# A graph network on one Trainium2 core: every fourth weighted one-hot of the relation stage made by ScalarE in three steps instead of by VectorE in one

## The chip, the cores and the metric

The kernel is one program on 1 core of one Trainium2 chip. Time is device microseconds (us) of one execution. Before the change it takes 2428.3 us, the median of 3 runs (2426.51 to 2430.05). Engines are named as in the profile: PE is TensorE (PEld its weight loads), DVE is VectorE, ACT is ScalarE, POOL is GpSimd, SP is SyncE.

## What is computed

A network of four blocks over 3125 nodes with 256 features and 53125 edges sorted by destination. Only the third block matters here; the others are graph convolutions, a mixture of experts and a routed feed-forward layer.

```
all_msg = einsum('nf,rfo->rno', h, weight)            # 16 relations, h = layernorm(x)
gate    = sigmoid(einsum('nf,rf->rn', h, gate_weight)[rel_type, src])
msg     = all_msg[rel_type, src] * norm * gate
x       = x + relu(segment_sum(msg, dst))
```

## The kernel before, in words

**The relation stage.** The sums are taken before the weights are applied. The edges are cut into 416 blocks of 128 (SUBS), four blocks make a quad. For each block POOL gathers the 128 source rows and their 16 gates by an indirect DMA (L559) into a ring of four quads. DVE works out the edges' values, gate times edge weight, four blocks at a time in four small steps (`value_step`, L1576). For every block t a matrix `spots` of 128 edges by 192 columns (16 relations by a window of 12 destinations) is made: it holds the edge's value in the column of its relation and destination, and zero elsewhere. This is the weighted one-hot. DVE makes it with one instruction, `spot(t)` at L1573: is iota equal to `rel_key`, times `value`. There are eight buffers of it (MBUF), so `spot(t)` waits until block t-8 has been multiplied.

**PE's order.** PE's instructions are written out in one sequence. Step t is the products of block t (`sub_products`, L892, four instructions), and after it up to two products of a finished tile (`tile_product`, L875, four instructions). There are 25 tiles of 128 nodes. Tile k can be multiplied once the block `last_sub(k)` = 17(k+1)+3 is in, call it L. Its 32 products stand in steps L+4 to L+19. Step L+20 has a block's products alone, and step L+21 begins the next tile. After the tiles 5, 10, 15 and 20 the column sums of the last five normalised tiles are put in at the end of step L+19 (`mean_products`, L866, 20 instructions of one column).

**DVE's order.** DVE's step t adds the products of block t to the sums in SBUF (`add_sums`, L1602), does one value step for the quad two ahead, makes `spot(t + 4)`, and at fixed distances behind the last block of a tile takes out the tile's rows (L1614, at L+21), their moments (L1619, at L+22) and, for every fifth tile, variance (at L+23), one over the deviation (at L+25) and five normalised rows (L1633, at L+26 to L+30).

**ACT's order.** ACT first zeroes the sums of tiles 0 to 2 and then, for each tile k, zeroes the room that tile k leaves, for tile k+3 (`zero_sums`, L1111): it waits for the last product of tile k. After every fifth tile it takes a square root (`ln_sqrt`, L1007) and copies five rows (L1180). Nothing in ACT's sequence says at which block these stand: each waits for its own semaphore.

**The first stages.** DVE works out tables for the edges in a serial chain (L1286 to L1376), `rel_key` among them at L1328 and L1330. ACT makes in the first layer a plain one-hot in two steps, Abs (L1033) and Relu (L1036), from a table `minus_src`; the change does with `minus_key` what these do.

Of the kernel before, what the change touches and what calls it, by code (L numbers as in the profile page):

```python
# [10 lines left out]
ACT = mybir.ActivationFunctionType  # L11
# [3 lines left out]
P = 128  # L15
# [4 lines left out]
TILES = -(-N_NODES // P)  # L20
ROWS = TILES * P
TAIL = N_NODES - (TILES - 1) * P
CHUNK = 5
# [8 lines left out]
RELS = 16  # L32
# [19 lines left out]
SUBS = GROUPS * GE  # L52
# [26 lines left out]
HELD = 3  # L79
HW = HELD * P + WIN  # L80
MW = RELS * WIN
MBUF = 8
# [3 lines left out]
def last_sub(tile):  # L86
    return min(17 * (tile + 1) + 3, SUBS - 1)
# [36 lines left out]
def _build(nc, a, out, ctx):  # L124
    def sb(name, shape, dt=F32):
        return ctx.enter_context(nc.sbuf_tensor(name, shape, dt))

    def sem(name):
        return ctx.enter_context(nc.semaphore(name))
# [10 lines left out]
    hau = sb("hau", [P, HPART + 10240])  # L140
    ha = hau[:, 0:HPART]
    union = hau[:, HPART:]
# [31 lines left out]
    dst_hot = hau[:, at:at + P]  # L174
    rel_value = hau[:, at + P:at + P + RELS]
    dst_rel = hau[:, at + P + RELS:at + P + RELS + SUBS]

    hh = union[:, 0:5120].rearrange("p (s m n) -> p s m n", s=2, m=FT)
    gw = union[:, 0:1536].rearrange("p (l k f) -> p l k f", l=3, k=HALVES)
# [4 lines left out]
    made = union[:, 3072:7168]  # L184
    src1h = made[:, 0:512].bitcast(BF16).rearrange("p (s j w) -> p s j w", s=KBUF, j=2)
    key1h = made[:, 512:2512].bitcast(BF16).rearrange("p (s t w b) -> p s t w b", s=KBUF, t=TILES, b=2)
    off_src = made[:, 2512:2768].rearrange("p (s w) -> p s w", s=2)
    iota_key = made[:, 2912:3212].bitcast(FP16).rearrange("p (t w b) -> p t w b", t=TILES, b=2)
    keytab = made[:, 3212:3420].bitcast(FP16)
# [44 lines left out]
    idx_src = sb("idx_src", [P, SUBS], I32)  # L234
    relc = sb("relc", [P, SUBS])
    rel_key = sb("rel_key", [P, SUBS])
    value = sb("value", [P, SUBS])
    iota_rel = sb("iota_rel", [P, RELS])
    iota_spot = sb("iota_spot", [P, MW])
# [1 line left out]
    held_tab = sb("held_tab", [1, SUBS], I32)  # L241
    off_tab = sb("off_tab", [1, 2 * Q0[STRIPS]], I32)
    pair_tab = sb("pair_tab", [1, SUBS // 2], I32)
    minus_src = sb("minus_src", [P, SUBS])
    gstat = sb("gstat", [P, 2, GE])
    npass_f = sb("npass_f", [P, 4])
    npass = sb("npass", [P, 2], I32)
# [48 lines left out]
        sem(n) for n in ("first_row", "hi_done", "r1_done", "mid_done", "lo_done"))  # L296
    zeroed, src_1h, key_1h, pair_mm, added = (sem(n) for n in ("zeroed", "src_1h", "key_1h", "pair_mm", "added"))
    cleared = sem("cleared")
    src_act, off_steps = sem("src_act"), sem("off_steps")
    stored = [sem("stored0"), sem("stored1")]  # L300
    loaded = [sem("loaded0"), sem("loaded1")]
# [278 lines left out]
    def _(pe):  # L580
# [304 lines left out]
        def sub_products(t):  # L885
            q = t // 4
            if t % 4 == 0:
                pe.wait_ge(gathered[q % SLOTS], 64 * (q // SLOTS + 1))
            pe.wait_ge(spot_made, t + 1)
            pe.wait_ge(sub_done, 4 * SLOTS + t - 3)  # L890
            for h in range(HALVES):
                mm = pe.matmul(ps[:, t % 4, h * MW:(h + 1) * MW], ring[:, q % SLOTS, t % 4, h * P:(h + 1) * P],  # L892
                               spots[:, t % MBUF, :], start=True, stop=True)
            mm.then_inc(sub_mm, 1)
# [106 lines left out]
    def _(act):  # L1001
# [3 lines left out]
        def ln_sqrt(i, c):  # L1005
            act.wait_ge(ln_var[i], c + 1)
            act.activation(rstd[:, :], rstd[:, :], ACT.Sqrt).then_inc(ln_sd[i], 1)  # L1007
# [99 lines left out]
        def zero_sums(tile):  # L1107
            if tile >= HELD:
                act.wait_ge(tile_mm, tile - HELD + 1)
            p0 = tile % HELD * P  # L1110
            act.activation(sums[:, :, p0:p0 + P], zeros, ACT.Copy).then_inc(sums_zero, 1)  # L1111
# [56 lines left out]
        act.activation(sums[:, :, HELD * P:HW], zeros[:, :, 0:WIN], ACT.Copy).then_inc(pads_zero, 1)  # L1168
        for tile in range(HELD):
            zero_sums(tile)  # L1170
        for tile in range(TILES):
            if tile + HELD < TILES:
                zero_sums(tile + HELD)
            if tile % CHUNK == CHUNK - 1:
                c = tile // CHUNK
                ln_sqrt(3, c)
                for u in range(CHUNK):
                    k = c * CHUNK + u
                    act.wait_ge(ln_row[3], k + 1)
                    act.activation(xn[:, k, :], rows[:, u, :], ACT.Copy).then_inc(rows_copied, 1)  # L1180
        act.activation(spare[:, 0:1], zero_f[:, 0:1], ACT.Exp)

        def turn_back(lo, hi):
# [35 lines left out]
    def _(v):  # L1219
# [87 lines left out]
        for c in range(STRIPS):  # L1307
# [19 lines left out]
        once.done(v.tensor_copy(relc[:, :].rearrange("p (g j) -> p g j", j=GE), column(2)))  # L1327
        once.done(v.scalar_tensor_tensor(out=rel_key[:, :], in0=relc[:, :], scalar=float(WIN), in1=dst_flat,  # L1328
                                         op0=ALU.mult, op1=ALU.add))
        v.tensor_tensor(rel_key[:, :], rel_key[:, :], base_t, ALU.subtract)  # L1330

        place = tmpc[0:1, :, :]
        once.done(v.tensor_scalar(place[:, 0, :], base_t[0:1, :], float(HELD * P), -float(HELD * P), ALU.is_ge,
# [236 lines left out]
        def spot(t):  # L1570
            if t >= MBUF:
                v.wait_ge(sub_mm, t - MBUF + 1)
            v.tensor_scalar(spots[:, t % MBUF, :], iota_spot[:, :], rel_key[:, t:t + 1], value[:, t:t + 1],  # L1573
                            ALU.is_equal, ALU.mult).then_inc(spot_made, 1)
# [107 lines left out]
        with v.If_eq(v.to_reg(narrow), 1):  # L1682
            steps = Steps(v, back_steps)
            for q in range(2):
                for step in range(4):
                    value_step(q, step)
            values_ready(0)
            for t in range(4):
                spot(t)
            for t in range(SUBS):  # L1690
                if t % 8 == 0:
                    _, places = nc.values_load_multi_w_load_instructions(
                        held_tab[0:1, t:t + 8], engines=DVE, min_val=0, max_val=HELD * P,
                        skip_runtime_bounds_check_because="clamped to the tiles held when the table is made")
                tile = (t + 4) // 17
                if t == 17 * tile - 4 and tile < TILES or t == 0:
                    v.wait_ge(sums_zero, tile + 1)
                add_sums(t, places[t % 8])
                if t // 4 + 2 < QUADS:
                    value_step(t // 4 + 2, t % 4)  # L1700
                if t + 4 < SUBS:
                    if t % 4 == 0:
                        values_ready(t // 4 + 1)
                    spot(t + 4)
                for tile in range(TILES):
                    back = t - last_sub(tile)
                    if back == 0 and tile and tile % HELD == 0:
                        fold(tile)
                    if back == 21:
                        tile_rows(tile)  # L1710
                    if back == 22:
                        tile_moments(tile)
                    if tile % CHUNK == CHUNK - 1:
                        c = tile // CHUNK
                        if back == 23:
                            chunk_variance(steps, c)
                        elif back == 25:
                            one_over_sd(steps, 3, c)
                        elif 26 <= back < 26 + CHUNK:
                            chunk_row(c, back - 26)  # L1720
            for tile in range(TILES):
                if last_sub(tile) + 21 >= SUBS:
                    tile_rows(tile)
                if last_sub(tile) + 22 >= SUBS:
                    tile_moments(tile)
            chunk_variance(steps, CHUNKS - 1)
            one_over_sd(steps, 3, CHUNKS - 1)
            for u in range(CHUNK):
                chunk_row(CHUNKS - 1, u)
# [116 lines left out]
```

## Time and profile before

| | |
|---|---|
| median of 3 runs | 2428.3 us (2426.51 to 2430.05) |
| the profiled execution's own time | 2427.78 us |
| its span, first to last instruction | 2426.0 us |
| mean granted PE clock | 0.977 of full speed |
| busy share PE / DVE / ACT / POOL | 91% / 46% / 25% / 34% |
| relation stage | some 1547 to 2205 us of the span |

The busy shares are averages over stages of different kinds. What bounds a stage is read from its own windows and waits. "PEclk" is the granted PE clock, 1.00 for 2.4 GHz and 0.50 for 1.2 GHz. In a row of instructions the idle time of the engine ahead of them and what ended it stand in brackets.

### The profile page before, as it was taken

Reading aid. Unit: us, or ns where it says so; the run is one execution under the profiler, and the core shown is the slowest. Engines: PE = TensorE matmul, PEld = TensorE weight load, DVE = VectorE, ACT = ScalarE, POOL = GpSimd, SP = SyncE. Lnnn points to the kernel's source line nnn. Section 1 sums busy time; section 2 is a strip of 40 time slices with the busy share of each in tenths; the row PEclk is TensorE's granted clock in tenths of the full one; section 3 lists DMA queues with packets and bytes.
Section 4 is the critical chain, followed back from the end, with each engine's and each line's share of the span. In section 5 each row is a group of like instructions: output and inputs, shape, how many; then the busy total and the mean of one; then the engine's idle time right before and its main releaser. Section 6 shows DMA issues by size and latency. Waiting matters only on the chain.

```text
span 2426.0 us, 31820 instructions
## 1 busy us (share of the span) xinstructions
PE 2217.3 (91%) x10936; PEld 1631.6 (67%) x10983; DVE 1127.3 (46%) x3023; ACT 616.0 (25%) x1129; POOL 813.0 (34%) x984
## 2 busy tenths in 40 slices
PE   4247999999999999999999999699999999998997
PEld 3113444465455556777777778589999999996776
DVE  6986777800000001333333433377667676762122
ACT  0055656521120000323233333301112121112221
POOL 1287888811113000000000000376666666650200
PEclk9998999999999999999999999799999999998999
DMA  4001121134113322000000001243333333321000
GB/s 110 0 1 55 67 97 42 45 104 128 58 41 108 109 79 73 0 1 12 7 6 11 1 24 45 70 110 97 91 95 93 95 93 95 95 56 36 11 22 21
DMA packets 110241, 139.85 MB, mean 58 GB/s; under 512 B 16113, under 2 KB 95930, under 8 KB 109962
## 3 DMA queue, kind: packets, MB, share of 16 engines
q1 hardware_dynamic: 86842, 79.72, 10.5%
q0 software_dynamic: 19968, 57.96, 8.8%
q8 instruction: 89, 1.46, 0.2%
q10 hardware_dynamic: 3280, 0.21, 0.1%
q14 instruction: 62, 0.51, 0.1%
HBM read 110.69 MB, written 27.16 MB: 57 GB/s over the span
## 4 chain that ended last, share of the span: by engine, by line
PE 81%; DVE 6%; issue 4%; POOL 3%; ACT 2%; DVEq 2%; DMA 1%; SPq 0%; PEld 0%; POOLq 0%; PEldq 0%
PE ps L663 21%; PE ps L875 14%; PE ps L892 11%; PE ps L796 7%; PE ps L813 7%; PE ps L836 6%; PE ps L990 4%; PE ps L976 3%; PE ps L685 3%; PE ps L642 1%; DVE hbs L1407 1%; POOL hau L501 1%; DVEq L1416 1%; DVE slot L1407 1%; PE ps L774 1%
## 5 line engine op out<-in xcount | busy, mean ns | idle before, releaser
L559 POOL DMA_INDIRECT hau<-node_table,idx_src x416 | 396.4, 953 | 985.8 <-issue 865.5
L875 PE MATMUL ps<-hbs,hau 128*128 128x256 f32 x1600 | 407.2, 380 | 0.0
L892 PE MATMUL ps<-hau 128*128 128x192 f32 x1664 | 339.5, 331 | 22.0 <-issue 15.7
L892 PEld LDWEIGHTS ps<-hau 128*128 128x128 f32 x1664 | 294.1, 192 | 45.5 <-issue 17.0
L875 PEld LDWEIGHTS ps<-hbs,hau 128*128 128x128 f32 x1600 | 295.1, 191 | 22.6
L1602 DVE TENSOR_TENSOR hau<-ps,hau 128x384 f32 x416 | 231.0, 555 | 167.9 <-PE ps L892 155.9
L663 PE MATMUL ps<-slot,hau 128*128 128x512 bf16 (+2 forms) x1179 | 245.0, 352 | 3.9 <-DVE slot L1407 2.9
L1557 DVE SCALAR_TENSOR_TENSOR hbs<-ps,rout,hbs 128x256 f32<-128x256 f32 x200 | 89.0, 480 | 324.2 <-PE ps L796 324.2
L1145 ACT ACTIVATE slot<-ps,bn_t,bn_s 128x640 f32<-128x640 f32 x160 | 141.0, 884 | 271.2 <-PE ps L813 152.9
L1111 ACT ACTIVATE hau<-zero_bf 128x4096 f32<-128x4096 bf16 x25 | 90.2, 3615 | 464.3 <-PE ps L875 464.3
L501 POOL TENSOR_SCALAR hau<-iota_w,hau 128x128 bf16<-128x128 f32 x236 | 174.3, 746 | 83.2 <-PE ps L644 49.9
L796 PE MATMUL ps<-hau,slot 128*128 128x256 f32 x800 | 187.4, 391 | 1.0 <-ACT slot L1145 1.0
L663 PE MATMUL ps<-hbs,hau 128*128 128x384 bf16 (+1 forms) x888 | 185.3, 351 | 2.6 <-DVE hbs L1407 2.2
L663 PEld LDWEIGHTS ps<-slot,hau 128*128 128x128 bf16 x1200 | 116.3, 97 | 103.2 <-issue 2.9
L836 PE MATMUL ps<-slot,hbs 128*128 128x320 f32 (+1 forms) x640 | 175.6, 427 | 3.9 <-ACT slot L1145 3.9
L796 PEld LDWEIGHTS ps<-hau,slot 128*128 128x128 f32 x800 | 157.2, 197 | 26.9 <-ACT slot L1145 1.4
L1428 DVE COPY xs<-ps 128x512 f32<-128x512 f32 (+1 forms) x21 | 13.3, 632 | 331.7 <-PE ps L672 331.7
L1573 DVE TENSOR_SCALAR hau<-iota_spot,rel_key,value 128x192 f32<-128x192 f32 x416 | 163.8, 394 | 0.2 <-issue 0.2
L836 PEld LDWEIGHTS ps<-slot,hbs 128*128 128x128 f32 x640 | 119.1, 190 | 47.5 <-ACT slot L1145 5.8
L642 PE MATMUL ps<-hau 128*128 128x500 bf16 x236 | 98.4, 417 | 49.4 <-DVE hau L1397 24.1
L663 PEld LDWEIGHTS ps<-hbs,hau 128*128 128x128 bf16 x900 | 86.8, 97 | 73.3 <-ACT xs L1056 1.5
L1397 DVE TENSOR_TENSOR hau<-hau 128x600 bf16<-128x600 f16 x236 | 130.9, 559 | 0.2
(276 smaller groups left out, 2697.7 us busy)
## 6 DMA issues: line engine op xcount, KB each, us to landing
slot<-counts SPq DMA_DIRECT2D x4, 3200.0 KB, 12.5
hbs<-counts SPq DMA_DIRECT2D x3, 3200.0 KB, 12.4
hau<-node_table,idx_src POOLq DMA_INDIRECT x416, 2.8
counts<-slot SPq DMA_DIRECT2D x2, 3200.0 KB, 11.5
counts<-hbs SPq DMA_DIRECT2D x2, 3200.0 KB, 11.6
hbs<-in_x SPq DMA_DIRECT2D x2, 3072.0 KB
counts<-slot SPq DMA_DIRECT2D x2, 2400.0 KB, 9.2
hbs<-counts SPq DMA_DIRECT2D x2, 2400.0 KB, 10.6
```

The lines of the kernel that those rows point to most:

```text
L501: g.tensor_scalar(src1h[:, m % KBUF, 0, :], iota_w[:, :], srctab[:, t:t + 1], None, ALU.is_equal).then_inc(src_1h, 1)
L559: g.indirect_dma_start(out=ring[:, q % SLOTS, t % 4, :], out_offset=None, in_=node_table[:, :], in_offset=bass.IndirectOffsetOnAxis(ap=idx ...
L663: mm = pe.matmul(s_bank(n, h)[:, 0:CN[c]], h_in[l][:, t, q, h * P:(h + 1) * P], counts[n % 2][:, t, QW:QW + CN[c]], start=(i == 0 and q == 0),
L796: mm = pe.matmul(y_at(u), h2[:, h, u * P:(u + 1) * P], wc[:, e, h, :], start=(h == 0), stop=(h == 1))
L813: mm = pe.matmul(ps[:, 2 * m + n, 0:streamed(c, n)], wa[:, e, h, m * P:(m + 1) * P], mix_xs(c)[:, h, n * NH:n * NH + streamed(c, n)], star ...
L836: mm = pe.matmul(ps[:, 2 * m + n, 0:streamed(c, n)], wb[:, e, h, m * P:(m + 1) * P], h1[:, h, n * NH:n * NH + streamed(c, n)], start=(h == ...
L875: mm = pe.matmul(ps[:, 4 + tile % 2, 0:D], sums[:, h * RELS + r, p0:p0 + P], rw[h][:, r, :], start=(i == 0), stop=(i == HALVES * RELS - 1))
L892: mm = pe.matmul(ps[:, t % 4, h * MW:(h + 1) * MW], ring[:, q % SLOTS, t % 4, h * P:(h + 1) * P], spots[:, t % MBUF, :], start=True, stop= ...
L1145: act.activation(h[:, m, :].rearrange("p (n w) -> p n w", n=2), ps[:, 2 * m:2 * m + 2, 0:NH], ACT.Relu, bias=bn_t[:, layer, col:col + 1], ...
L1397: v.tensor_tensor(key1h[:, m % KBUF, :, 0:WIN, :], keytab[:, t:t + 2].unsqueeze(1).unsqueeze(1).to_broadcast([P, TILES, WIN, 2]), iota_key ...
L1573: v.tensor_scalar(spots[:, t % MBUF, :], iota_spot[:, :], rel_key[:, t:t + 1], value[:, t:t + 1], ALU.is_equal, ALU.mult).then_inc(spot_ma ...
L1602: v.tensor_tensor(window, ps[:, t % 4, 0:HALVES * MW].rearrange("p (a d) -> p a d", d=WIN), window, ALU.add).then_inc(sub_done, 1)
```

## The change

- `act_spot(t)`, new, on ACT: for t = 3, 7, 11, ... (t % 4 == 3, 104 of the 416 blocks) it makes the weighted one-hot in three dependent instructions: Abs(iota - key), Relu(1 - that), Copy(that times value). It waits for block t-8's products and for the quad's four value steps, and for each of its own steps. The middle results lie in `near`, two buffers.
- DVE no longer makes those blocks. Its counting semaphore is waited for by PE with a new formula, and for t % 4 == 3 PE waits for `spot_act`.
- ACT's sequence in this stage gets a written-out order: a loop over t from 0 to 455, in which `act_spot(t)` stands at t % 4 == 3, `zero_sums(tile + 3)` at L+22 of each tile (behind the spot where both have the same t), `ln_sqrt` at L+24 and the five row copies at L+28 to L+32 of every fifth tile. It stands under a branch on `npass`, the old loop in the other arm.
- DVE's first stage gets one more wait and one more instruction, `minus_key` = -`rel_key`, 128x416. `minus_src` moves from a tensor of its own into an unused part of `union`.

```
+    near = hau[:, at:at + 2 * MW].rearrange("p (s w) -> p s w", s=2)
...
+    minus_src = union[:, 2560:2976]
...
+    minus_key = sb("minus_key", [P, SUBS])
...
-    minus_src = sb("minus_src", [P, SUBS])
...
-            pe.wait_ge(spot_made, t + 1)
+            if t % 4 == 3:
+                pe.wait_ge(spot_act, t // 4 + 1)
+            else:
+                pe.wait_ge(spot_made, t - t // 4 + 1)
...
-        for tile in range(TILES):
-            if tile + HELD < TILES:
-                zero_sums(tile + HELD)
...
+        def act_spot(t):
+
+            if t >= MBUF:
+                act.wait_ge(sub_mm, t - MBUF + 1)
+            act.wait_ge(value_steps, t // 4 * 4 + 4)
+            n = t // 4
+            piece = near[:, n % 2, :]
+            act.activation(piece, iota_spot[:, :], ACT.Abs, bias=minus_key[:, t:t + 1]).then_inc(near_steps, 1)
+            act.wait_ge(near_steps, 2 * n + 1)
+            act.activation(piece, piece, ACT.Relu, bias=1.0, scale=-1.0).then_inc(near_steps, 1)
+            act.wait_ge(near_steps, 2 * n + 2)
+            act.activation(spots[:, t % MBUF, :], piece, ACT.Copy, scale=value[:, t:t + 1]).then_inc(spot_act, 1)
...
+        here = act.value_load(npass[0:1, 1:2], min_val=0, max_val=1)
+        with act.If_eq(act.to_reg(here), 1):
+            for t in range(SUBS + 40):
+                if t % 4 == 3 and t < SUBS:
+                    act_spot(t)
+                for tile in range(TILES):
+                    back = t - last_sub(tile)
+                    if back == 22 and tile + HELD < TILES:
+                        zero_sums(tile + HELD)
+                    if tile % CHUNK == CHUNK - 1:
+                        if back == 24:
+                            ln_sqrt(3, tile // CHUNK)
+                        elif 28 <= back < 28 + CHUNK:
+                            normal_row(tile // CHUNK, back - 28)
...
-        v.tensor_tensor(rel_key[:, :], rel_key[:, :], base_t, ALU.subtract)
+        once.done(v.tensor_tensor(rel_key[:, :], rel_key[:, :], base_t, ALU.subtract))
+        v.tensor_scalar(minus_key[:, :], rel_key[:, :], -1.0, None, ALU.mult)
...
-            for t in range(4):
+            for t in range(3):
                 spot(t)
...
-                    spot(t + 4)
+                    if t % 4 < 3:
+                        spot(t + 4)
```

## Rows read from the trace of the kernel before

**Rows 1.** The page's busy times over the whole span.
```profile
PE 2217.3 (91%) x10936; PEld 1631.6 (67%) x10983; DVE 1127.3 (46%) x3023; ACT 616.0 (25%) x1129; POOL 813.0 (34%) x984
```
**Rows 2.** Windows: length, busy time of PE, PEld, DVE, ACT, POOL, PEclk, DMA.
```profile
1545.00:1592.00 47.00, 25.30 (x112) 21.01 (x113) 23.26 (x76) 11.28 (x5) 31.44 (x33) 0.74 0.35 94
1900.00:2000.00 100.00, 100.00 (x539) 93.47 (x538) 69.95 (x223) 16.81 (x11) 63.51 (x67) 1.00 0.35 96
```
**Rows 3.** Groups by line from 1592 to 2177 us: busy us, mean ns, idle before.
```profile
L875 PE MATMUL ps<-hbs,hau 128*128 128x256 f32 x1472 | 379.4, 380 | 0.0
...
L892 PE MATMUL ps<-hau 128*128 128x192 f32 x1565 | 317.0, 328 | 0.7 <-DVE hau L1573 0.7
...
L1573 DVE TENSOR_SCALAR hau<-iota_spot,rel_key,value 128x192 f32<-128x192 f32 x391 | 154.0, 394 | 0.2 <-issue 0.2
```
**Rows 4.** Waits from 1592 to 2177 us: in total, times, longest.
```profile
ACT hau L1111 <- PE ps L875: 464.3, 22, 58.4
DVE hau L1602 <- PE ps L892: 154.6, 287, 3.2
```
**Rows 5.** Timeline, PE and ACT behind the last product of tile 0.
```profile
1616.58 1.46 PE L892 MATMUL ps<-hau 128*128 128x192 f32 x8
...
1616.78 3.62 ACT L1111 ACTIVATE hau<-zero_bf 128x4096 f32<-128x4096 bf16 x1 [58.37 <-PE ps L875]
...
1620.26 0.81 PE L892 MATMUL ps<-hau 128*128 128x192 f32 x4
...
1621.77 0.81 PE L892 MATMUL ps<-hau 128*128 128x192 f32 x4
```
**Rows 6.** Timeline of ACT: the zeroings behind tiles 6 and 11.
```profile
1769.88 3.62 ACT L1111 ACTIVATE hau<-zero_bf 128x4096 f32<-128x4096 bf16 x1 [25.16 <-PE ps L875]
...
1896.43 3.62 ACT L1111 ACTIVATE hau<-zero_bf 128x4096 f32<-128x4096 bf16 x1 [23.48 <-PE ps L875]
```
**Rows 7.** Timeline, PE and ACT behind the last product of tile 14.
```profile
1971.02 3.62 ACT L1111 ACTIVATE hau<-zero_bf 128x4096 f32<-128x4096 bf16 x1 [21.25 <-PE ps L875]
...
1977.29 0.21 ACT L1007 ACTIVATE rstd<-rstd 128x5 f32<-128x5 f32 x1 [2.65 <-DVE rstd L1273]
...
1977.52 0.81 PE L892 MATMUL ps<-hau 128*128 128x192 f32 x4
...
1981.37 0.42 ACT L1180 ACTIVATE slot<-rows 128x256 f32<-128x256 f32 x1 [3.88 <-DVE rows L1633]
```
**Rows 8.** Groups by line of ACT, whole span, shapes apart.
```profile
L1033 ACT ACTIVATE hau<-iota_w,minus_src 128x128 f32<-128x128 f32 x236 | 93.4, 396 | 64.4 <-PE ps L644 63.8
...
L1036 ACT ACTIVATE hau<-hau 128x128 bf16<-128x128 f32 x236 | 73.1, 310 | 7.5
...
L1068 ACT ACTIVATE hau<-rows,dinv 128x256 f32<-128x256 f32 x50 | 24.6, 492 | 0.0
```
**Rows 9.** Timeline of ACT in the first layer: the two-step one-hot.
```profile
125.28 0.31 ACT L1036 ACTIVATE hau<-hau 128x128 bf16<-128x128 f32 x1
125.50 0.39 ACT L1033 ACTIVATE hau<-iota_w,minus_src 128x128 f32<-128x128 f32 x1
125.91 0.31 ACT L1036 ACTIVATE hau<-hau 128x128 bf16<-128x128 f32 x1
```
**Rows 10.** Timeline of DVE in the chain that makes the tables.
```profile
102.19 0.36 DVE L1333 TENSOR_SCALAR hbs<-hbs 1x416 f32<-1x416 f32 x1
```
**Rows 11.** Window in which the granted clock falls, columns as in rows 2.
```profile
1743.00:1746.00 3.00, 3.00 (x11) 2.94 (x11) 1.04 (x4) 1.71 (x1) 0.00 (x0) 0.54 0.16 46
```
**Rows 12.** Waits from 1551 to 1592 us: in total, times, longest.
```profile
PE ps L892 <- DVE hau L1573: 5.4, 5, 1.6
POOL hau L559 <- DVE hau L1602: 1.5, 5, 0.3
```
**Rows 13.** Window of L559 alone: length, POOL busy, PEclk, DMA.
```profile
1551.00:1592.00 41.00, 31.25 (x33) 0.78 0.39 107
```
**Rows 14.** L559 by its source line: ns min/median/max, first and last start.
```profile
L559 POOL DMA_INDIRECT hau<-node_table,idx_src x416: 940/947/1186, 1550.8 to 2157.1; - x139
```

More of the change, by code:

```diff
@@ L176, in _build @@
     dst_rel = hau[:, at + P + RELS:at + P + RELS + SUBS]
+    at += P + RELS + SUBS
+    near = hau[:, at:at + 2 * MW].rearrange("p (s w) -> p s w", s=2)
     hh = union[:, 0:5120].rearrange("p (s m n) -> p s m n", s=2, m=FT)
@@ L298, in _build @@
     cleared = sem("cleared")
+    spot_act, near_steps = sem("spot_act"), sem("near_steps")
     src_act, off_steps = sem("src_act"), sem("off_steps")
@@ L1170, in _ @@
             zero_sums(tile)
-        for tile in range(TILES):
-            if tile + HELD < TILES:
-                zero_sums(tile + HELD)
[L1174 to L1180, printed above, removed]
+        def act_spot(t):
[9 more added lines that the diff above has]
+            act.activation(spots[:, t % MBUF, :], piece, ACT.Copy, scale=value[:, t:t + 1]).then_inc(spot_act, 1)
@@ new lines, in normal_row @@
+        def normal_row(c, u):
+            k = c * CHUNK + u
+            act.wait_ge(ln_row[3], k + 1)
+            act.activation(xn[:, k, :], rows[:, u, :], ACT.Copy).then_inc(rows_copied, 1)
+        here = act.value_load(npass[0:1, 1:2], min_val=0, max_val=1)
[12 more added lines that the diff above has]
+                            normal_row(tile // CHUNK, back - 28)
@@ L1181, in _ @@
+        with act.Else():
+            for tile in range(TILES):
+                if tile + HELD < TILES:
+                    zero_sums(tile + HELD)
+                if tile % CHUNK == CHUNK - 1:
+                    ln_sqrt(3, tile // CHUNK)
+                    for u in range(CHUNK):
+                        normal_row(tile // CHUNK, u)
         act.activation(spare[:, 0:1], zero_f[:, 0:1], ACT.Exp)
```

## The prediction, made before the changed kernel had run

> **What bounds the kernel now.** I began with the page's busy times: PE is busy for 91% of the span and no other engine for half of it [rows 1]. That is an average, so next came the windows of the stage that is changed. From 1900 to 2000 us PE is busy for 100.0 of 100 us at full clock, DVE for 69.95, ACT for 16.81 [rows 2]. The groups by line say the same for the whole steady part, 1592 to 2177 us: ahead of L875 PE never idled, ahead of L892 it idled for 0.7 us, and that one wait was for a one-hot of DVE [rows 3]. The waits show the other side: DVE stood 154.6 us in 287 waits for PE's block products, ACT 464.3 us for tile products [rows 4]. The reader is to see that DVE's one-hots are off the path here. The 104 that are taken off it, 104 x 0.394 = 41 us of DVE's busy time [rows 3], buy nothing in this stretch. Only in the lead-in, 1545 to 1592 us, is PE not full (25.3 of 47 us) [rows 2].
>
> So the question is not what DVE saves, but whether ACT can be late. PE has no slack, and whatever it waits is added to the end.
>
> **The price of one one-hot on ACT.** No row shows this shape, so I build it. Abs with a per-partition bias took 0.396 us for 128 columns, Relu with constants 0.310, Copy with a per-partition scale 0.492 for 256 [rows 8]. A constant Copy of 256 columns took 0.42 [rows 7], so 128 columns more cost 0.11 us, and 64 cost 0.05. For 192 columns: 0.45 + 0.36 + 0.44 = 1.25 us. A dependent step starts 0.02 us after its forerunner's end, while an independent one starts 0.09 us before it [rows 9]. With two handovers and some 0.04 for PE's, the chain is 1.33 us; behind another instruction it can start 0.09 sooner, so 1.25 net. The bounds are 1.1 (no handover) and 1.7 (three times 0.492 and the new waits). ACT's total, 104 x 1.25 = 130 us, fits easily in its 464 us of waiting.
>
> The Trainium skill ("ScalarE: Activation LUTs", section "What ACT_TABLE_LOAD costs") gives 186 ns plus 0.833 ns a column, and 93 ns more for each per-partition operand; as an estimate from that page the three steps are 0.44 + 0.35 + 0.44 = 1.23 us, and the stall terms below would sum to 7.9 instead of 8.3. The rows have the say.
>
> **Where ACT is late.** With room for eight one-hots ACT may begin block t when PE has done t-8, some seven steps ahead. That cover is lost where a long wait stands ahead of the one-hot on ACT's own queue, and the change writes such an order. I measure from the start Z of a zeroing, which follows a tile's last product at once. The zeroing takes 3.62 us. The x8 row holds steps L+20 and L+21; L+22 follows, L+23 starts at Z+3.48, L+24 at Z+4.99 [rows 5]. Since L+22 is where the zeroing stands, the first one-hot behind it depends on the tile number k, as L and k have the same remainder by 4:
> - k % 4 == 0: the next one-hot is block L+23. It is ready at Z + 3.62 + 1.25 = Z+4.87, PE wants it at Z+3.48. **1.4 us late.** These are k = 0, 4, 8, 12, 16 and 20 (zeroing ends with k = 21). Behind tile 20 the mean products stand between: an interval with them is 2.23 us longer (23.48 us of idle behind tile 10 against 21.25) [rows 6, 7], which covers it. Five stalls: 7.0 us.
> - k % 4 == 3: block L+24, wanted at Z+4.99, ready at Z+4.87. Zero, with 0.1 to spare; if the chain costs 0.3 more, 4 x 0.2 us (tile 15 has mean products).
> - k % 4 == 1 and 2: blocks L+26 and L+25 have 1.5 us and more in hand.
> - The square roots at L+24 wait for DVE's variance. Behind tile 14 (remainder 2) the next one-hot is L+25, wanted at Z+6.50; the root ends at Z+6.48 [rows 7], so the one-hot comes at Z+7.8. **1.3 us late**, once. Tile 9 has one step more, just enough; tiles 4 and 19 more.
> - The row copies: the first starts at Z+10.35 and ends at Z+10.77 [rows 7], a one-hot behind it is there at Z+12.0, and step L+29 starts at Z+12.5 (four steps of 1.51 behind L+25). Nothing.
>
> Together 8.3 us in six stalls; with the chain's bounds 7 to 11. While PE stands, DVE's adds, the gathers behind them and the next tile's zeroing all slip with it, and none is nearer to being late than before. PE runs at its streaming rate, so it can't catch up.
>
> **The other parts.** `minus_key` lengthens DVE's serial table chain, ahead of all work of PE: one instruction like L1333, 0.36 us [rows 10], nothing hides it: +0.4. `minus_src` elsewhere: nothing, its two users are the same. The branch on ACT comes behind the first three zeroings, while the first gathers are under way; it is covered by PE's idle time in the lead-in, 21.7 of 47 us [rows 2]. Lead-in: its pace is the gathers', 33 in 41 us [rows 13], one each 1.24 us; POOL waited for DVE 1.5 us in five waits of 0.3. PE did wait for one-hots of DVE, 5.4 us [rows 12], but the values in them come from those gathers. I take -0.3, between 0 and -1.5.
>
> **The clock.** Behind the 20 one-column mean products the granted clock fell to 0.54 in 1743 to 1746 us [rows 11]. Behind tile 5 the interval was 1.68 us longer than behind tile 10, with the same instructions in it (25.16 against 23.48 us of idle) [rows 6]: a fall costs about 1.7 us. Six stalls of 1.4 us are weaker than 2.2 us of one-column products, and of those not each had a fall. I take one fall, +1.7, with 0 and six (+10.2) as bounds; the falls of before may also go, down to -3.4.
>
> **The sum:** 8.3 + 0.4 - 0.3 + 1.7 = +10.1 us. The profiled execution's own time is 2427.78, 0.5 under the median, so the same sum against the median gives 2428.3 + 10.1 = **2438.4 us**, 0.4% slower.
>
> **The rivals.**
> - The clock falls behind every stall: 8.3 + 0.1 + 10.2, or **2447**. For it: the clock has two levels here and PE falls silent. Against: not even all of the longer stretches of mean products had a fall behind them. 8%.
> - The stalls are real but given back: the short end of the stalls (7) and both falls of before gone (-3.4) leave +4, **2432**, no change that can be seen. Or ACT is earlier than I think; but the zeroing alone ends at Z+3.62 with L+23 wanted at Z+3.48, so it can't be on time. 15%.
> - Faster. The lead-in is where DVE decides: if its steps and not the gathers' own rate set the pace, the 5.4 us that PE waited for one-hots and 0.7 later could go, **2422** if ACT were never late. It decides if POOL's gathers are held by DVE's adds, and the rows have 1.5 us of that [rows 12]. The other way to it is that gathers get shorter beside a quieter DVE: the shortest took 0.940 us, the median 0.947 [rows 14], and 33 of them at the shortest save 0.2 us. 5%. The Trainium skill ("SBUF — State Buffer", "SBUF: two separate sides") says that a VectorE instruction using both read ports shuts GpSimd out for its whole length, whereas ScalarE never contends; by that rule a gather held by a one-hot would be longer by up to 0.4 us; a few are (the longest took 1.186) [rows 14], the median is not.
> - The change not doing what it says: DVE took the branch on `npass` that makes L1573 one-hots, and ACT's branch reads the same word. Left at 0.
>
> **How the numbers follow.** The forecast, +2.7 (7 + 0.4 - 1.3 - 3.4) to about +20, has 72%; with the clock rival slower has 80%, the same 15%, faster 5%. I call "same" what is within 0.2% (4.9 us), about what a measurement of this kernel can tell from no change. The range: from 2430, into the second rival, to 2449, past the first.
>
> **What would show it.** Right: PE idle ahead of L892 in 1592 to 2180 us of 8 to 9 us in place of 0.7, released by ACT, in six waits of 1.3 to 1.5 us, five of them with an L1111 of ACT directly ahead and one with a square root; DVE's waiting for PE up by some 40 us and no shorter stage; ACT's three steps near 0.45, 0.36 and 0.44 us, with no table load among them; the lead-in as long as before. Wrong: waits of PE for ACT behind tiles of other remainders, which means a longer chain; a lead-in shorter by several us; or a total wait much under 7 us, which would break the reading of step L+23.

## The result, and the profile after

The changed kernel takes 2439.05 us, the median of 6 runs (2437.56 to 2443.57), against 2427.88 us (6 runs) before: ratio 1.0049, interval 1.0039 to 1.0060. Forecast were 2438.4 us. Five more runs later, beside others of the kernel before (median 2428.55 us), gave 2439.43 us and 1.0046 (1.0033 to 1.0060). It is slower by some 11 us, or 0.5%.

The profiled execution happened to be one of the longer ones, 2443.0 us with a span of 2441.3. PE's six waits for ACT are the same in a second trace.

The groups by line, 1592 to 2190 us, against [rows 3] (L892 is now L899, L875 is L879, L1573 is L1611):

```profile
L879 PE MATMUL ps<-hbs,hau 128*128 128x256 f32 x1472 | 379.6, 381 | 0.0
...
L899 PE MATMUL ps<-hau 128*128 128x192 f32 x1576 | 320.0, 328 | 9.7 <-ACT hau L1189 7.4 <-DVE hau L1611 2.2
...
L1611 DVE TENSOR_SCALAR hau<-iota_spot,rel_key,value 128x192 f32<-128x192 f32 x296 | 119.9, 405 | 0.0
...
L1189 ACT ACTIVATE hau<-hau,value 128x192 f32<-128x192 f32 x98 | 44.6, 455 | 3.2
L1185 ACT ACTIVATE hau<-iota_spot,minus_key 128x192 f32<-128x192 f32 x98 | 43.8, 447 | 166.7 <-DVE value L1629 166.7
L1187 ACT ACTIVATE hau<-hau 128x192 f32<-128x192 f32 x98 | 35.6, 363 | 3.1
```

The waits of the same stretch, against [rows 4]:

```profile
DVE hau L1640 <- PE ps L899: 188.8, 299, 3.1
ACT hau L1118 <- PE ps L879: 176.4, 22, 10.8
...
PE ps L899 <- ACT hau L1189: 7.4, 6, 1.3
```

The reader is to see three things. DVE has 34 us less in one-hots (154.0 to 119.9), and its waiting for PE has grown by as much (154.6 to 188.8); in the second trace it is 37 us less and 38 us more. What DVE was spared, it waits. ACT has ample time: it still waits 176.4 us for tile products, and 166.7 us for values. And yet PE, which idled 0.7 us before, now waits for ACT, six times, 7.4 us in all. The 2.2 us for DVE beside them are 0.7 us as before and 1.5 of the lead-in, which begins later in this trace and so reaches into the window. An average of ACT's load would not have shown the six waits.

One of the six, in the timeline of PE and ACT behind tile 0, against [rows 5]:

```profile
1621.32 3.62 ACT L1118 ACTIVATE hau<-zero_bf 128x4096 f32<-128x4096 bf16 x1 [9.96 <-PE ps L879]
...
1623.29 0.81 PE L899 MATMUL ps<-hau 128*128 128x192 f32 x4
...
1624.85 0.44 ACT L1185 ACTIVATE hau<-iota_spot,minus_key 128x192 f32<-128x192 f32 x1
1625.32 0.36 ACT L1187 ACTIVATE hau<-hau 128x192 f32<-128x192 f32 x1
1625.71 0.45 ACT L1189 ACTIVATE hau<-hau,value 128x192 f32<-128x192 f32 x1
...
1626.22 0.92 PE L899 MATMUL ps<-hau 128*128 128x192 f32 x4 [1.26 <-ACT hau L1189]
```

Step L+22 is the row at 1623.29. L+23 would have followed 1.51 us later, at Z+3.48; its one-hot begins only as the zeroing ends, and PE starts at Z+4.90. The time lost is more than the idle time: it is read from the distance of the zeroings, undisturbed 3.62 + 21.25 = 24.87 us [rows 7]. ACT's timeline around tiles 0 to 2:

```profile
1647.71 3.62 ACT L1118 ACTIVATE hau<-zero_bf 128x4096 f32<-128x4096 bf16 x1 [6.27 <-PE ps L879]
1672.57 3.62 ACT L1118 ACTIVATE hau<-zero_bf 128x4096 f32<-128x4096 bf16 x1 [7.79 <-PE ps L879]
```

From tile 0 to tile 1 it is 1647.71 - 1621.32 = 26.39 us, from tile 1 to tile 2 it is 24.86. So such a stall costs 1.53 us. The same 26.39 stands behind tiles 4, 8, 12 and 16, and nowhere else among the zeroings; an interval with mean products in it is 27.1 us, or 28.8 where the clock fell, which puts a fall at 1.7 us. The sixth stall is behind tile 14, against [rows 7]:

```profile
1981.69 3.62 ACT L1118 ACTIVATE hau<-zero_bf 128x4096 f32<-128x4096 bf16 x1 [7.79 <-PE ps L879]
...
1987.97 0.21 ACT L1014 ACTIVATE rstd<-rstd 128x5 f32<-128x5 f32 x1 [2.66 <-DVE rstd L1310]
...
1989.45 0.92 PE L899 MATMUL ps<-hau 128*128 128x192 f32 x4 [1.09 <-ACT hau L1189]
...
2007.92 3.62 ACT L1118 ACTIVATE hau<-zero_bf 128x4096 f32<-128x4096 bf16 x1 [5.64 <-PE ps L879]
```

Here the one-hot stands behind a square root, and the tile takes 26.23 us, 1.37 more. Five of 1.53 and one of 1.37 make 9.0 us. What the change adds elsewhere is `minus_key` in DVE's chain of tables, against [rows 10]; it takes 0.38 us, and with the wait ahead of it the next work of DVE, PE and ACT begins 0.7 us later:

```profile
L1368 DVE TENSOR_SCALAR minus_key<-rel_key x1: 376/376/376, 102.6 to 102.6; 128x416 f32<-128x416 f32 x1
```

By the end of the first layer little of these 0.7 us is left to see: its last product starts at 481.7 us before, at 482.0 and 481.8 in the two traces of the changed kernel, and at 483.0 in the run without a quarter of the one-hots, whose program is the same up to there as before. So 9.0 us of the 11 are placed. The interval of the first runs begins at 9.5 us (1.0039), that of the later ones at 8.0 (1.0033), so most or all of the other 2 us can be scatter; no trace shows them as a cost of the change.

**What in the difference is not the change.** First and last start of the stage's two lines of PE, by source line: the changed kernel's first trace, then its second.

```profile
L879 PE MATMUL ps<-hbs,hau x1600: 378/379/634, 1596.6 to 2218.2; 128*128 128x256 f32 x178
L899 PE MATMUL ps<-hau x1664: 325/326/657, 1568.7 to 2190.6; 128*128 128x192 f32 x185
```
```profile
L879 PE MATMUL ps<-hbs,hau x1600: 379/379/634, 1592.2 to 2215.4; 128*128 128x256 f32 x178
L899 PE MATMUL ps<-hau x1664: 326/326/657, 1564.2 to 2187.8; 128*128 128x192 f32 x185
```

In the first trace the block products begin 5.0 us later than before (1563.7), in the second 0.5 us. So of the first trace's 15 us some 4.5 are not the change's: from 500 us to the stage the granted clock stood at its lower level for 37.5 us, against 27.3 both before and in the second trace. Behind the stage it is 1.7 us longer again. In the second trace, 11.0 us over before, 9.0 are the stalls, 1.7 one more fall of the clock in the stage, and some tenths the rest. To compare the stage alone, I take the length from the first to the last start of the tile products (L875, L879), and from it 1.7 us for each fall of the clock in it. Falls are counted in windows of 100 us; one shows as a PEclk of 0.98 or 0.99. These are those of the second trace, PE alone (length, busy, PEclk, DMA):

```profile
1600.00:1700.00 100.00, 98.74 (x524) 1.00 0.37 100
1700.00:1800.00 100.00, 98.74 (x524) 0.98 0.33 91
1800.00:1900.00 100.00, 98.74 (x524) 0.98 0.34 91
1900.00:2000.00 100.00, 97.65 (x518) 1.00 0.35 94
2000.00:2100.00 100.00, 98.74 (x533) 1.00 0.34 93
2100.00:2200.00 100.00, 100.00 (x524) 0.98 0.24 65
```

There are three falls. In four windows PE is idle for one stall of 1.26 us, in 1900 to 2000 for two (1.26 and 1.09), in the last for none. All kernels of the study follow in one table, in us (the median's number of runs in brackets). Each ratio is to runs of the kernel before taken in the same round, whose medians were 2427.88 (first two lines), 2428.55 (changed again, one-hots first, order without one-hots, zeroing in halves), 2428.25 (half on ACT again, means spread) and 2428.96 us (the others). Five kernels in which PE waits for nobody but once for DVE, 0.7 us, agree in the last but one column within 0.1 us:

| kernel | median | ratio to before (interval) | stage | falls | stage less falls | over before |
|---|---|---|---|---|---|---|
| before | 2427.88 (6) | | 612.6 | 2 | 609.2 | |
| changed | 2439.05 (6) | 1.0049 (1.0039 to 1.0060) | 621.6 | 2 | 618.2 | 9.0 |
| changed, again | 2439.43 (5) | 1.0046 (1.0033 to 1.0060) | 623.2 | 3 | 618.1 | 8.9 |
| one-hots first | 2428.64 (11) | 1.0001 (0.9992 to 1.0010) | 610.8 | 1 | 609.1 | -0.1 |
| order without one-hots | 2428.84 (11) | 1.0002 (0.9993 to 1.0011) | 610.9 | 1 | 609.2 | 0.0 |
| zeroing in halves | 2430.03 (11) | 1.0005 (0.9996 to 1.0014) | 614.3 | 2 | 610.9 | 1.7 |
| root behind the one-hot | 2440.44 (5) | 1.0048 (1.0034 to 1.0062) | 621.9 | 3 | 616.8 | 7.6 |
| half on ACT | 2441.45 (5) | 1.0051 (1.0037 to 1.0065) | 626.0 | 1 | 624.3 | 15.1 |
| half on ACT, again | 2442.72 (5) | 1.0059 (1.0045 to 1.0073) | 624.3 | 0 | 624.3 | 15.1 |
| a quarter not made | 2429.17 (11) | 0.9997 (0.9988 to 1.0006) | 612.5 | 2 | 609.1 | -0.1 |
| half on ACT, one-hots first | 2427.62 (11) | 0.9995 (0.9986 to 1.0004) | 610.2 | 1 | 608.5 | -0.7 |
| one-hots first, means spread | 2427.18 (11) | 0.9996 (0.9987 to 1.0005) | 609.2 | 0 | 609.2 | 0.0 |

### The profile page after: what moved, and what is told of

Read it like the earlier page. It is cut to its first block, busy times and chain, and to the rows that moved or that the text cites. A ratio compares the mean times of both kernels' runs of the same rounds, so it can differ in the third digit from the quotient of the medians.

```text
span 2441.3 us, 32136 instructions
## 1 busy us (share of the span) xinstructions
PE 2222.9 (91%) x10936; PEld 1634.8 (67%) x10983; DVE 1100.7 (45%) x2920; ACT 742.0 (30%) x1441; POOL 810.3 (33%) x984
## 4 chain that ended last, share of the span: by engine, by line
PE 80%; DVE 7%; issue 4%; POOL 3%; ACT 2%; DVEq 2%; DMA 1%; SPq 0%; PEld 0%; POOLq 0%; PEldq 0%
PE ps L667 21%; PE ps L879 14%; PE ps L899 10%; PE ps L800 7%; PE ps L817 7%; PE ps L840 6%; PE ps L997 4%; PE ps L983 3%; PE ps L689 3%; PE ps L646 1%; DVE slot L1445 1%; POOL hau L505 1%; DVE hbs L1445 1%; DVEq L1454 1%; PE ps L778 1%
## 5 line engine op out<-in xcount | busy, mean ns | idle before, releaser
L879 PE MATMUL ps<-hbs,hau 128*128 128x256 f32 x1600 | 407.4, 380 | 0.0
L899 PE MATMUL ps<-hau 128*128 128x192 f32 x1664 | 338.7, 330 | 30.4 <-issue 15.7
L899 PEld LDWEIGHTS ps<-hau 128*128 128x128 f32 x1664 | 292.3, 192 | 56.0 <-issue 18.1
L879 PEld LDWEIGHTS ps<-hbs,hau 128*128 128x128 f32 x1600 | 295.2, 191 | 22.5
L800 PEld LDWEIGHTS ps<-hau,slot 128*128 128x128 f32 x800 | 158.2, 198 | 27.1 <-ACT slot L1152 1.4
L1118 ACT ACTIVATE hau<-zero_bf 128x4096 f32<-128x4096 bf16 x25 | 90.2, 3616 | 176.4 <-PE ps L879 176.4
L1063 ACT ACTIVATE xs<-ps 128x512 f32<-128x512 f32 (+1 forms) x21 | 11.6, 551 | 381.3 <-PE ps L676 381.3
```

Source lines behind the costliest of these rows:

```text
L800: mm = pe.matmul(y_at(u), h2[:, h, u * P:(u + 1) * P], wc[:, e, h, :], start=(h == 0), stop=(h == 1))
L879: mm = pe.matmul(ps[:, 4 + tile % 2, 0:D], sums[:, h * RELS + r, p0:p0 + P], rw[h][:, r, :], start=(i == 0), stop=(i == HALVES * RELS - 1))
```

## The experiments

My theory was that nothing but the order on ACT's queue makes PE wait. Against it stood: the three steps are too slow in themselves; ACT's load is too high; the branch, the longer sequence or `minus_key` costs; the gain from DVE is real and hidden by a larger loss.

**One-hots first.** The cleanest test moves the one-hots four places ahead in ACT's written order and touches nothing else.

```
-                if t % 4 == 3 and t < SUBS:
-                    act_spot(t)
+                if t == 0:
+                    act_spot(3)
+                if t % 4 == 3 and t + 4 < SUBS:
+                    act_spot(t + 4)
```

> The changed kernel with ACT's one-hots four places earlier in its written order, so that the block wanted next is always made ahead of a zeroing or a square root. Theory (PE waits only because the one-hot stands behind a long instruction or a long wait on ACT's queue): all six waits of PE for ACT vanish, 9.0 us less in the stage, and the time is that of the kernel before plus 0.4 to 0.7 us for minus_key less 0.4 in the lead-in: 2428 to 2429 us, ratio to before 1.000 to 1.001. Rival (the three steps or their handovers are too slow for PE whatever the order, or ACT's work disturbs another engine): waits of PE for ACT stay, 5 us or more over before.

Measured: 2428.64 us, ratio 1.0001. No wait of PE for ACT is left, and the stage is that of before. ACT's three steps are the same 104 as in the changed kernel. So neither their length nor their number cost anything that can be seen; where they stood did. Its waits, 1580 to 2190 us, are those of a kernel in which ACT waits for values, not PE for ACT:

```profile
ACT hau L1185 <- DVE value L1631: 285.6, 73, 5.0
DVE hau L1642 <- PE ps L899: 180.1, 296, 3.1
...
ACT hau L1118 <- PE ps L879: 54.3, 20, 4.8
```

**The order without the one-hots.** The branch, the written order, `minus_key` and the moved `minus_src` stay; DVE makes all one-hots.

```
-                if t % 4 == 3 and t < SUBS:
-                    act_spot(t)
...
-            if t % 4 == 3:
-                pe.wait_ge(spot_act, t // 4 + 1)
-            else:
-                pe.wait_ge(spot_made, t - t // 4 + 1)
+            pe.wait_ge(spot_made, t + 1)
...
-                    if t % 4 < 3:
-                        spot(t + 4)
+                    spot(t + 4)
```

> The changed kernel, but DVE makes all 416 one-hots again; the branch, the written order of ACT, minus_key and the moved minus_src stay. Theory: 0.4 to 0.7 us over before, all of it ahead of the first layer, ratio 1.000 to 1.0005; no wait of PE for ACT. Rival (the branch, the longer sequence of ACT or the one more instruction of DVE carries the loss, or shifts the whole so that PE's clock falls more often elsewhere): 3 us or more over before.

Measured: 2428.84 us, ratio 1.0002, the stage as long as before. What stays of the change costs at most 2.7 us by the interval, which can't tell 0.7 us from none. The rival, 3 us or more over before, is out.

**Zeroing in halves.** The first of two ways to take one kind of stall away and leave the other.

```
-                        zero_sums(tile + HELD)
+                        zero_half(tile + HELD, 0)
+                    if back == 23 and tile + HELD < TILES:
+                        zero_half(tile + HELD, 1)
```

> The changed kernel with each zeroing of 4096 columns cut into two of 2048, the second behind the one-hot of step L+23. Theory: a half takes 0.19 + 2048 x 0.835 / 1000 = 1.9 us, so the one-hot behind it is there at Z+3.2, ahead of Z+3.48: the five waits behind zeroings vanish (7.6 us less than the changed kernel), the one behind the square root of tile 14 stays (1.3 us). About 2431.5 us if the changed kernel is at 2439. Rival (the waits come from the square roots and row copies or from the number of steps): less than 3 us gained, or none.

Measured: 2430.03 us. The profile lists one wait of PE for ACT, behind the square root of tile 14, in the waits of 1580 to 2190 us:

```profile
PE ps L899 <- ACT hau L1196: 1.1, 1, 1.1
```

The stage is 1.7 us over before, where 1.3 were forecast. 1.37 are that wait. The other 0.4 are four delays too short to be listed: behind tiles 3, 7, 11 and 19 step L+24 starts 1.62 us behind the step before it in place of 1.51. There both halves stand ahead of the one-hot, and together they take 3.71 us, not 3.62; that is how little was in hand at L+24. The length of the single instruction ahead of the one-hot of L+23 was what PE waited for: half of it fits in the time in hand, the whole does not.

**Root behind the one-hot.** The other way round.

```
-                        if back == 24:
+                        if back == 25:
```

> The changed kernel with the square root one place later in ACT's order (L+25 in place of L+24), so that behind tile 14 the one-hot of step L+25 is made ahead of it; the zeroings stay where they are. Theory: the sixth wait of PE for ACT (1.1 us idle, 1.4 us of time) vanishes, the five behind zeroings stay: five waits of 1.26 us, 7.7 us of the stage, about 1.4 us less than the changed kernel, 2438 us if that is at 2439.3. Rival (the root's lateness only moves to DVE, which waits for it and is then late with the next adds): six waits or no gain.

The trace agrees: five waits, each 1.26 us, and a stage shorter by 1.3 us than the changed kernel's once falls are out. The waits, 1590 to 2190 us:

```profile
PE ps L899 <- ACT hau L1189: 6.3, 5, 1.3
```

The median does not show it: 2440.44 us of five runs from 2436.59 to 2443.92. A difference of 1.4 us is below what five runs of this kernel tell; by time alone this run is inconclusive.

**Half on ACT.** Does the rule say how many stalls there are when the pattern changes?

```
-                if t % 4 == 3 and t < SUBS:
+                if t % 2 == 1 and t < SUBS:
                     act_spot(t)
...
-            if t % 4 == 3:
-                pe.wait_ge(spot_act, t // 4 + 1)
-            else:
-                pe.wait_ge(spot_made, t - t // 4 + 1)
+            if t % 2 == 1:
+                pe.wait_ge(spot_act, t // 2 + 1)
+            else:
+                pe.wait_ge(spot_made, t // 2 + 1)
```

> Every second block on ACT (t odd) in place of every fourth, ACT's order as in the change. Theory, by the rule of the changed kernel (a one-hot at L+23 behind a zeroing costs 1.53 us, one at L+25 behind a root 1.37 us): now every even tile is hit, k = 0, 2, ... 20 without 10 and 20, which have mean products behind them, so nine stalls of 1.53, and the roots of tiles 4 and 14, two of 1.37: 16.5 us in eleven waits, 17 us over before with minus_key, about 2445.5 us. Rival (cost in proportion to the one-hots on ACT): twice the changed kernel's loss, 2428.5 + 22 = 2450 us; rival (a fixed cost of the branch and the order): 2439 us as before.

Eleven waits came, as forecast, and in the places forecast. The waits of 1590 to 2190 us:

```profile
PE ps L899 <- ACT hau L1189: 12.7, 11, 1.3
```

The stage was 15.1 us over before, not 16.5. The nine behind zeroings are the same 1.26 us, but the two behind roots are shorter. The timeline behind tile 14:

```profile
1986.51 0.92 PE L899 MATMUL ps<-hau 128*128 128x192 f32 x4 [1.26 <-ACT hau L1189]
...
1989.05 0.21 ACT L1014 ACTIVATE rstd<-rstd 128x5 f32<-128x5 f32 x1 [2.60 <-DVE rstd L1310]
...
1990.54 0.76 PE L899 MATMUL ps<-hau 128*128 128x192 f32 x3 [0.74 <-ACT hau L1189]
```

The first of the two stalls holds up PE by 1.53 us, but DVE's variance, which the root waits for, slipped by 0.37 us less: the DVE one-hot that stood ahead of it in the changed kernel takes just that and is now ACT's. So the second wait is 0.74 us and not 1.1, and behind tile 4 it is 0.68. By the distances of the zeroings the two cost 1.00 and 0.94 us, which makes 15.7 us of stalls with the nine. The missing 0.6 is a small gain: in both kernels with half of the one-hots on ACT, PE's one wait of 0.7 us for DVE at the start of this stretch [rows 3] is gone. The median, 2441.45 us, is 4 us under my figure, and only 1.4 of that is the stage. This called for a second trace.

> The kernel with every second block on ACT once more, unchanged, as its median (2441.45 us) was 4 us under the 2445.5 forecast while its eleven waits were there. Theory (the stalls cost what was forecast, and the granted clock happened to fall less: one fall of 3.4 us in its stage against two or three in the traces of the changed kernel): with falls taken out the stage is again 15 to 16 us longer than before's; the median comes to 2441 to 2446. Rival (stalls beside each other are partly made good): the stage with the falls taken out is under 13 us longer than before's.

Again 15.1 us over before in the stage, with falls out, eleven waits, and 2442.72 us. The stalls stand as they were: by them alone the time would be some 2443 us, and the two traces had one fall and none against two before, which is 1.7 to 3.4 us less. That the medians are lower for the same reason is not shown, as only one execution of each is traced. The loss is not in proportion to the one-hots on ACT (that would be 2450), but to the tiles whose next one-hot stands too near.

**Half on ACT, one-hots first.** The same 208 one-hots, but four places ahead.

```
+                if t == 0:
+                    act_spot(1)
+                    act_spot(3)
-                if t % 2 == 1 and t < SUBS:
-                    act_spot(t)
+                if t % 2 == 1 and t + 4 < SUBS:
+                    act_spot(t + 4)
```

> Every second block on ACT as in the run with odd blocks, but with the one-hots four places earlier in ACT's order. Theory (only the order decides; ACT's 208 x 1.3 = 270 us of one-hots fit in its idle time): no wait of PE for ACT, time that of before plus 0.7, 2428 to 2430 us. Rival (twice the load fills ACT around the roots and row copies, where 0.3 us were in hand): some waits of PE for ACT, 2 to 6 us over before.

No wait of PE for ACT, 2427.62 us, ratio 0.9995 with an interval that holds 1. Twice the load on ACT costs nothing in this order; the stage is even 0.7 us shorter than before, by the wait for DVE that is gone. With the run before this pair is the strongest of the study: the same work, 14 us apart by order alone.

**A quarter not made.** What could DVE's relief bring at most? In the kernel before, a quarter of the one-hots is left out.

```
+            if t % 4 == 3 and t >= MBUF:
+                return
             if t >= MBUF:
                 v.wait_ge(sub_mm, t - MBUF + 1)
...
-            pe.wait_ge(spot_made, t + 1)
+            pe.wait_ge(spot_made, t + 1 - max(0, (t + 1) // 4 - 2))
```

> The kernel before, but DVE doesn't make the one-hots of t = 11, 15, 19, ... and nothing else makes them: PE multiplies by what the buffer held eight blocks ago, so this part of the relation sums is left out. It shows the most that taking them from DVE can bring. Theory (PE bounds the stage, the lead-in goes by the gathers): 0 to 0.7 us less than before, ratio 0.9997 to 1.000. Rival (DVE's queue holds the adds and so the gathers and PE): several us less, 5 or more.

2429.17 us, ratio 0.9997 (0.9988 to 1.0006), and a stage of the same length: nothing that can be measured. A quarter of the one-hots taken from DVE is worth nothing here even when nobody else has to make them. No gain was hidden under the loss.

**Means spread.** The forecast had a term for the clock, so I asked what its falls in this stage follow.

```
-                if means < CHUNKS and t == last_sub(5 * means + 4) + 36:
-                    mean_products(means)
-                    means += 1
+                if means < CHUNKS and 0 <= t - last_sub(5 * means + 4) - 36 < CHUNK:
+                    u = t - last_sub(5 * means + 4) - 36
+                    mean_products(means, (u,))
+                    means += u == CHUNK - 1
```

> The kernel with the one-hots four places earlier, and beside it PE's 20 one-column mean products spread: four instructions at the end of each of five steps in place of all 20 at the end of one. The same work. Theory (the fall of the clock in this stage comes behind the 2.2 us of one-column products): no fall in the relation stage, 1.7 to 3.4 us less in it than with the one-hots first alone, 2425.5 to 2427 us, ratio 0.9990 to 0.9995. Rival (the falls come from elsewhere, or each small group costs its own start): falls stay, time as the one-hots first alone or 1 us more.

There is no fall in this stage. But its length, 609.2 us, is not under that of other kernels with their falls taken out, the median (2427.18 us, ratio 0.9996, 0.9987 to 1.0005) can't be told from before, and one trace of another kernel (half on ACT, again) had no fall either. The gain in time that I had forecast was not shown.

## Why the prediction was right, and where it missed

**What bounds the stage: right.** PE had no slack and the relief of DVE by a quarter bought nothing; the run without a quarter of the one-hots shows it. Only with half of them gone does the one wait of 0.7 us for DVE vanish.

**Where ACT is late: right in place and number.** Six waits, behind tiles 0, 4, 8, 12, 16 and 14, none behind 20, none for the row copies. Five further kernels took them away or multiplied them as the rule says. The 0.1 us in hand behind the tiles 3, 7, 11 and 19 was read rightly too, as the halved zeroings show. The price of the three steps was 0.447, 0.363 and 0.455 us against 0.45, 0.36 and 0.44. By the Trainium skill ("ScalarE: Activation LUTs", "What ACT_TABLE_LOAD costs") the estimate was 1.23 us for them; the trace has 1.27 and decides. That estimate is 0.02 us a stall under mine, so with it the six would sum to 8.2 us and not to the 7.9 that I wrote. The upper bound of 11 us for the stalls left out the four at L+24 that a chain of 1.7 us would have brought.

**The size of a stall: short by a tenth.** I had 1.4 and 1.3 us; measured were 1.53 and 1.37. I took PE's own start late as the whole shift. The four instructions of the delayed step also take 0.92 us in the row in place of 0.81. The term is 9.0 us in place of 8.3. In turn, idle time as the profile counts it is 7.4 us, not the 8 to 9 that I wrote: the shift and the idle time are not the same number, and I named one for the other.

**The clock: missed.** I charged one fall, +1.7 us, to the stalls. Six traces have stalls of PE for ACT, 40 in all, and none of these has a fall of the clock at it; the falls in this stage stand behind mean products, 11 in these six traces and 7 in the six without stalls. In the two traces with most stalls, eleven each, there were one fall and none. That the forecast came out within 1 us of the median is in part luck: without this 1.7 and with the stalls at their measured 9.0, its sum is 9.1 us, where the medians differ by 11.2 and 10.9. The fall that I charged stood in for 0.7 missing from the stalls and for a part of the 2 us that no trace places. The rival with a fall behind every stall is out.

**`minus_key`:** 0.4 forecast; the instruction is 0.38, with the wait ahead of it 0.7 at the first node rows. I wrote that nothing hides it; by the end of the first layer only 0.3 and 0.1 us of it are seen, less than two traces differ there for the same program. **Lead-in:** 27.9 us from the first block product to the first tile product in place of 28.3, as forecast, and 28.0 when a quarter was not made: DVE's one-hots are worth at most these 0.4 us there, so the gathers remain as what sets its pace, though no run changed them. A gather took 0.950 us in the mean after the change and 0.953 before. By the Trainium skill ("SBUF — State Buffer", "SBUF: two separate sides"), which has a VectorE instruction on both ports shut GpSimd out, they would gain by fewer one-hots on DVE if the one-hot were such an instruction. No run here shows it: with all one-hots back on DVE, in the order without one-hots on ACT, the mean is 0.951.

**The rivals.** No change and faster are both out: the interval begins at 1.0039. With the order mended neither kernel is told from before, so no gain lay behind the loss either.

## What to carry to other kernels

An engine with three quarters of its time free can still stop the one that bounds the kernel, if it takes its instructions in order and one long instruction, or one long wait, stands just ahead of a short piece that is due. Before work is moved to such an engine, count for each long item in its queue when the next short one is due; then write the short ones as many places ahead as their buffers allow. And when the bounding engine is full, ask first what the relief of another can be worth: here it was nothing, and every risk of the move was for that.

## What the runs showed of the hardware beyond this

Single executions of one and the same program differ by up to 7 us (before: 2425.3 to 2432.7). Falls of PE's granted clock, to 1.2 from 2.4 GHz, for 3.4 us each in this stage, are a part of it: executions of the kernel before with a mean clock of 0.977, 0.978 and 0.979 took 2429.6, 2428.7 and 2427.4 us in the mean. They are not all of it: the 21 with 0.977 alone go from 2427.9 to 2431.9, and the first layer's last product starts anywhere from 481.1 to 484.8 us in the twelve traces. Nor does a low clock always cost: in the changed kernel's first trace it was 0.68 from 125 to 200 us, where PE was busy for 40 of 75 us, against 1.00 in the second, and the first layer ended 0.2 us later. These are the windows over two stalls and, last, behind the mean products of tile 10, in the changed kernel (length, busy times, PEclk, DMA):

```profile
1624.00:1632.00 8.00, 6.74 (x36) 5.93 (x35) 4.49 (x15) 4.54 (x10) 5.53 (x7) 1.00 0.41 116
1725.00:1735.00 10.00, 8.74 (x46) 7.77 (x45) 7.05 (x28) 5.16 (x10) 5.92 (x7) 1.00 0.31 87
...
1880.00:1884.00 4.00, 4.00 (x16) 3.56 (x15) 2.30 (x7) 2.84 (x7) 1.08 (x2) 0.66 0.13 37
```

PE idle for 1.26 us within such a stretch: the clock stays at 1.00. PE busy without a gap, but with 20 products of one column for 2.3 us: the clock falls in some executions, and not in others, at the same place in the program. Why once and not another time stays open; the kernel with the means spread had no such fall in its one trace, and so had one without that edit.
